# A place in the round for each engine's part of a step

**Trace summary.** One profiled execution on the slowest core, in us unless ns is written; L12 is line 12 of the kernel. 1 busy time (PEld: TensorE's weight loads), 2 busy tenths in 40 slices (PEclk: granted clock), 3 DMA queues, 4 the chain that ended last, 5 costly groups with the idle time before them and its releaser, 6 DMA issues.

```text
span 1560.1 us, 19371 instructions
## 1 busy us (share of the span) xinstructions
PE 1346.7 (86%) x6882; PEld 1071.7 (69%) x6882; DVE 1037.2 (66%) x2284; ACT 830.2 (53%) x1345; POOL 313.9 (20%) x377
## 2 busy tenths in 40 slices
PE   4586988989899997989889898999979898898936
PEld 3465667866688676876678666886768767786626
DVE  4554577676786667675776767866776757866365
ACT  3423357554566447554475545664475545655246
POOL 1300223012310224001230123102240023301010
PEclk9987999999999999999999999999999999999958
DMA  8401624127232344127141272323441271321202
GB/s 283 68 1 41 204 54 94 61 65 240 35 87 75 129 134 82 41 75 239 25 94 61 65 240 36 87 75 127 136 82 41 75 249 28 82 62 54 75 17 65
DMA packets 61904, 147.54 MB, mean 95 GB/s; under 512 B 4720, under 2 KB 21232, under 8 KB 61680
## 3 DMA queue, kind: packets, MB, share of 16 engines
q1 hardware_dynamic: 45424, 112.75, 21.3%
q0 software_dynamic: 16384, 33.56, 12.5%
HBM read 142.09 MB, written 4.19 MB: 94 GB/s over the span
## 4 chain that ended last, share of the span: by engine, by line
PE 65%; DVE 17%; ACT 8%; POOL 4%; issue 3%; DMA 3%; SPq 0%; DVEq 0%; ACTq 0%; POOLq 0%
PE acc_q L1160 7%; PE acc_p L988 7%; PE acc_p L986 7%; PE acc_p L987 7%; PE tr_q L986 5%; PE tr_q L987 5%; PE tr_q L988 5%; PE acc_q L1246 5%; PE tr_q L995 3%; DVE ub L821 3%; PE tr_q L1153 2%; DMA conv<-in_adj_t 2%; POOL rr L451 2%; DVE stat L766 2%; PE tr_p L995 2%
## 5 line engine op out<-in xcount | busy, mean ns | idle before, releaser
L986 PE MATMUL acc_p<-adj_hi,y_lo 128*128 128x512 f32 x512 | 206.4, 403 | 21.9 <-DVE adj_lo L795 21.9
L988 PE MATMUL acc_p<-adj_hi,y_hi 128*128 128x512 f32 x512 | 202.2, 395 | 0.0
L987 PE MATMUL acc_p<-adj_lo,y_hi 128*128 128x512 f32 x512 | 202.0, 395 | 0.0
L886 DVE TENSOR_TENSOR a_f<-a_f,row_in 128x512 f32<-128x512 f32 x128 | 93.9, 740 | 131.6 <-ACT a_f L634 131.6
L634 ACT ACTIVATE a_f<-tr_q 128x512 f32<-128x512 f32 x128 | 76.4, 597 | 175.5 <-PE tr_q L1153 175.4
L1246 PE MATMUL acc_q<-h,pt 128*128 128x128 f32 x1024 | 136.1, 283 | 0.2 <-DVE xb L975 0.2
L1246 PEld LDWEIGHTS acc_q<-h,pt 128*128 128x128 f32 x1024 | 128.3, 197 | 3.5 <-DVE xb L975 0.5
L1160 PE MATMUL acc_q<-a_f,msg 128*128 128x512 f32 x256 | 129.5, 592 | 0.0
L986 PEld LDWEIGHTS acc_p<-adj_hi,y_lo 128*128 128x128 f32 x512 | 97.7, 191 | 41.2 <-issue 21.8
L986 PE MATMUL tr_q<-conv_in,w_lo 128*128 128x512 f32 x208 | 117.9, 567 | 0.0
L475 POOL TENSOR_TENSOR nmax<-em,minus 128x1 f32<-128x1 f32 x64 | 33.7, 526 | 406.3 <-ACT em L678 406.3
(11 more groups left out here) (246 smaller groups left out, 3213.0 us busy)
## 6 DMA issues: line engine op xcount, KB each, us to landing
adj_in<-in_adj_t SPq DMA_DIRECT2D x64, 512.0 KB, 6.9
row_in<-in_adj_t SPq DMA_DIRECT2D x64, 512.0 KB, 3.8
conv<-in_adj_t POOLq DMA_DIRECT2D x64, 512.0 KB, 5.7
row_in<-in_adj SPq DMA_DIRECT2D x64, 512.0 KB, 3.7
xb<-in_x SPq DMA_DIRECT2D x8, 512.0 KB, 5.2
out<-xb SPq DMA_DIRECT2D x16, 256.0 KB, 5.3
stage_w<-in_wpack SPq DMA_DIRECT2D x1, 1856.0 KB, 17.3
stage_c<-in_cpack SPq DMA_DIRECT2D x1, 832.0 KB, 6.4
```

Source lines behind the costliest of these rows:

```text
L886: dve.tensor_tensor(a, a, row_in[:, slot, fs(s % 2)], ALU.mult).then_inc(a_m_ok.sem, 1)
L986: pe.matmul(dst, l_lo, r_hi, start=first, stop=False)
L987: pe.matmul(dst, l_hi, r_lo, start=False, stop=False)
L988: return pe.matmul(dst, l_hi, r_hi, start=False, stop=last)
```

**Starting point.**

| what | value |
|---|---|
| time, median of 3 | 1563.14 us (1555.98 to 1568.62) |
| time of the profiled execution | 1561.91 us |
| its span | 1560.1 us |
| granted TensorE clock, mean | 0.955 |
| busy: PE, DVE, ACT, POOL | 1346.7, 1037.2, 830.2, 313.9 us |
| chain that ended last: PE, DVE, ACT | 65%, 17%, 8% |

**Computes.**

```python
h = relu(layernorm(x)); x = x + L0(h, adj)     # silu(rmsnorm((eps*h + adj@h)@W1 + b1))@W2 + b2, 512 hidden
h = relu(layernorm(x)); x = x + L1(h, adj)     # h@W.T, then three hops curr = (adj/rowsum)@curr, weighted sum, leaky relu
h = relu(layernorm(x)); x = x + L2(h)          # 1x1 conv, 17-tap conv, A = exp(-dist(s)) (1024x1024), A@msg, GRU cell
h = relu(layernorm(x)); x = x + L3(h, adj)     # softmax over exp(leaky(adj*(s2 + s1))), where adj > 0, times h
```

**Change tried.** WHEN has new numbers for all steps. A new table, LATER, adds to the number of a step on one engine alone, and each engine has its own sorted list. The sums may pass a round's end, and the number of rounds follows the largest of them. The steps with n = 0 and 1 to 8 are p_load and p_fetch of the eight blocks; 43, 44, 47, 51 and 56 are p_z of blocks 0 to 4; 49 is the first p_silu, 53 and 58 are the first two p_turn.

```diff
 WHEN = [
-    10, 15, 92, 92, 97, 127, 127, 127, 144, 217, 217, 247, 254, 290, 303, 311, 335, 181, 181, 181, 200, 207,
-    216, 165, 226, 271, 272, 273, 276, 276, 277, 277, 277, 277, 277, 277, 277, 278, 278, 283, 285, 285, 286,
-    287, 287, 287, 288, 289, 289, 289, 290, 291, 291, 292, 294, 295, 298, 298, 303, 304, 304, 304, 304, 304,
...
+    384, 314, 338, 338, 341, 347, 424, 482, 485, 16, 28, 28, 28, 30, 73, 136, 197, 22, 27, 164, 170, 197, 206,
+    65, 206, 220, 261, 240, 268, 249, 284, 262, 287, 272, 287, 287, 274, 298, 279, 304, 307, 286, 292, 310, 312,
+    62, 294, 332, 62, 313, 302, 335, 84, 306, 320, 310, 340, 87, 311, 346, 327, 311, 347, 164, 314, 348, 327,
...
+LATER = dict(
+    tensor={53: 33, 58: 35, 64: 33, 70: 32, 76: 8, 82: 8, 86: 2, 89: 6, 93: 19, 94: 79, 106: 20, 109: 24, 116:
...
+    vector={17: 69, 18: 73, 23: 159, 27: 21, 29: 12, 31: 6, 36: 8, 38: 12, 41: 14, 42: 8, 46: 10, 50: 15, 55:
...
+    scalar={21: 9, 22: 15, 23: 174, 24: 25, 25: 13, 33: 1, 45: 232, 48: 232, 52: 218, 57: 223, 63: 147, 69: 140,
...
+    gpsimd={},
+    sync={318: 419, 345: 334})
 assert len(WHEN) == len(CHAIN)
-BODY = [(WHEN[n] // ROUND,) + CHAIN[n] for n in sorted(range(len(CHAIN)), key=lambda n: (WHEN[n] % ROUND, -WHEN[n], n))]
-LAST = max(WHEN) // ROUND
+BODY, LAST = {}, 0
+for engine, shift in LATER.items():
+    when = [WHEN[n] + shift.get(n, 0) for n in range(len(CHAIN))]
+    BODY[engine] = [(when[n] // ROUND,) + CHAIN[n] for n in sorted(range(len(CHAIN)), key=lambda n: (when[n] % ROUND, -when[n], n))]
+    LAST = max(LAST, max(when) // ROUND)
...
-        def walk(eng, steps):
+        def walk(eng, engine, steps):
             for i in range(B + LAST):
-                for lag, name, *args in BODY:
+                for lag, name, *args in BODY[engine]:
                     if name in steps and 0 <= i - lag < B:
                         steps[name](i - lag, *args)
```

More of the change, by code:

```diff
@@ L127 @@
 WHEN = [
[17 rows of a table removed]
-assert len(WHEN) == len(CHAIN)
-BODY = [(WHEN[n] // ROUND,) + CHAIN[n] for n in sorted(range(len(CHAIN)), key=lambda n: (WHEN[n] % ROUND, -WHEN[n], n))]
-LAST = max(WHEN) // ROUND
[17 rows of a table added]
+LATER = dict(
+    tensor={53: 33, 58: 35, 64: 33, 70: 32, 76: 8, 82: 8, 86: 2, 89: 6, 93: 19, 94: 79, 106: 20, 109: 24, 116:
+        13, 119: 5, 180: 7, 194: 30, 197: 55, 199: 47, 202: 50, 204: 45, 207: 45, 209: 41, 212: 43, 214: 52,
+        217: 42, 245: 2, 276: 2, 285: 11, 287: 13, 296: 14, 298: 15},
+    vector={17: 69, 18: 73, 23: 159, 27: 21, 29: 12, 31: 6, 36: 8, 38: 12, 41: 14, 42: 8, 46: 10, 50: 15, 55:
+        16, 61: 16, 67: 19, 73: 4, 80: 2, 94: 62, 95: 73, 96: 73, 126: 3, 129: 4, 139: 139, 140: 126, 182: 6,
+        184: 5, 187: 5, 189: 3, 192: 3, 244: 3, 246: 242, 247: 243, 251: 23, 253: 26},
+    scalar={21: 9, 22: 15, 23: 174, 24: 25, 25: 13, 33: 1, 45: 232, 48: 232, 52: 218, 57: 223, 63: 147, 69: 140,
[5 rows of a table added]
+    gpsimd={},
+    sync={318: 419, 345: 334})
+assert len(WHEN) == len(CHAIN)
+BODY, LAST = {}, 0
[3 more added lines that the diff above has]
+    LAST = max(LAST, max(when) // ROUND)
 def build(nc, x, adj, adj_t, wpack, vpack, l3pack, cpack, cols, out):
@@ L411, in q_out @@
                              xb[b % XB][:, hb(f), :]).then_inc(out_sent[b % XB].sem, 16)
-            walk(sp, dict(p_load=p_load, p_fetch=p_fetch, q_row=q_row, q_out=q_out))
+            walk(sp, "sync", dict(p_load=p_load, p_fetch=p_fetch, q_row=q_row, q_out=q_out))
             for n in range(XB):
@@ L475, in q_att @@
                     pool.tensor_tensor(nmax[:, i:i + 1], em[:, i:i + 1], minus[:, :], ALU.mult).then_inc(nmax_ok.sem, 1)
-            walk(pool, dict(p_setup=p_setup, p_ln=ln, q_ln=ln, p_dacc=p_dacc, p_sq=p_sq, q_split=q_split, q_ht32=q_ht32,
+            walk(pool, "gpsimd", dict(p_setup=p_setup, p_ln=ln, q_ln=ln, p_dacc=p_dacc, p_sq=p_sq, q_split=q_split, q_ht32=q_ht32,
                             q_gru=q_gru, q_att=q_att))
@@ L690, in q_turn @@
                 act.activation(pt[:, n % 2, :], late[0], ACT.Copy).then_inc(pt_ok.sem, 1)
-            walk(act, dict(p_setup=p_setup, p_ln=ln, p_adj=p_adj, p_agg=p_agg, p_sq=p_sq, p_gate=p_gate, p_turn=p_turn,
+            walk(act, "scalar", dict(p_setup=p_setup, p_ln=ln, p_adj=p_adj, p_agg=p_agg, p_sq=p_sq, p_gate=p_gate, p_turn=p_turn,
                            p_hop=p_hop, p_out=p_out, q_ht=q_ht, q_s=q_s, q_conv1=q_conv1, q_msg=q_msg, q_ker=q_ker,
@@ L976, in q_out @@
                 last.then_inc(out_ok.sem, 1)
-            walk(dve, dict(p_setup=p_setup, p_ln=ln, p_adj=p_adj, p_deg=p_deg, p_agg=p_agg, p_gate=p_gate, p_silu=p_silu, p_x1=p_x1,
+            walk(dve, "vector", dict(p_setup=p_setup, p_ln=ln, p_adj=p_adj, p_deg=p_deg, p_agg=p_agg, p_gate=p_gate, p_silu=p_silu, p_x1=p_x1,
                            p_hop=p_hop, p_out=p_out, q_ln=ln, q_ht=q_ht, q_s=q_s, q_ker=q_ker, q_split=q_split, q_y=q_y, q_nmp=q_nmp,
@@ L1247, in q_edge @@
                 last.then_inc(edge_done.sem, 1)
-            walk(pe, dict(p_setup=p_setup, p_prod0=p_prod0, p_eps=p_eps, p_deg=p_deg, p_prod=p_prod, p_z=p_z, p_turn=p_turn, p_w2=p_w2,
+            walk(pe, "tensor", dict(p_setup=p_setup, p_prod0=p_prod0, p_eps=p_eps, p_deg=p_deg, p_prod=p_prod, p_z=p_z, p_turn=p_turn, p_w2=p_w2,
                           p_hop=p_hop, p_out=p_out, q_ht=q_ht, q_s=q_s, q_msg=q_msg, q_ker=q_ker,
```

**Effect.** New time over old: 0.9911, so faster.

The changed kernel takes 1548.58 us (1544.9 to 1554.64, median of 7). Its ratio to the kernel before is 0.9911, with a 95% interval of 0.9883 to 0.9939: faster by 0.9%, where 2.2% was forecast. The profiled execution took 1550.43 us, and its span is 1548.6 us against 1560.1 us.

The account below looks back on a forecast made before the run. The matmul engine was taken to bound the kernel; 39 us saved in 1020, some 45 us over the overlapped stretch, with 10 us given back: 1563 - 45 + 10 = 1528 us, range 1485 to 1575 us.

Parts of the forecast that it names:

- 60% of the MLP's 49.0 us of waits goes: Matmul engine's waits in the first MLP, 49.0 us of 1020 us: about 60% (29 us) expected to go.
- 10 of the other 43.8 us go: Matmul engine's waits outside the first MLP, 43.8 us in the same 1020 us: 10 us expected to go.
- 10 us given back by the rearranged queues: New waits that the rearranged queues make, expected to cost 10 us of the saving.
- SyncE's queue holds x up: Slower case: x loaded behind five adjacency blocks, each of eight batches waiting 9 us, only 35 us saved, giving 1600 us.

**Why the prediction was right in direction and wrong in reason and size.**

The prediction expected the matmul engine (PE) to wait less, and had no term for its clock. The direction came true by a cause that it did not name, which is luck. It forecast 1528 us; the kernel took 1548.58 us, 0.9% less than before (ratio 0.9911, 0.9883 to 0.9939).

**The main cause.** The gain is TensorE's clock: with the new orders it falls less often, in the first layer's MLP and behind it. (In the MLP, PE does three steps for each of eight blocks: p_z, the product with W1; p_turn, a transpose; p_w2, the product with W2.) Over the six full rounds, from the second batch's first p_z to the last batch's, PE ran at half clock for 47.8 us before and for 10.2 us after. PE's busy time over the span fell by 18.5 us for the same 6882 matmuls, while its idle time rose by 7 us.

What the falls cost is read from rounds of the same order. In the old order an MLP takes 33.7 us with the clock up through the fourth p_w2, and up to 35.3 us without; the stretch of the third layer's distance matmuls (q_ker) takes 33.3 us with the clock up and 34.4 to 36.0 us without. In these two parts the falls cost 11.5 us of six rounds before and 3.2 us after, a difference of 8.3 us, and the six rounds became 8.5 us shorter. The order by itself moved little: a round in which the clock never fell took 178.5 us in the old order (with the idle matmuls of the next paragraph) and 177.7 to 179.3 us in the new. Whole executions agree, though only two can be compared: one of the old order with a mean granted clock of 0.961, the highest it shows, took 1554.88 us, and one of the new order with 0.961, its lowest, took 1554.64 us.

The clock was also held up on purpose. With the old order on every engine, and PE's waits in the MLP filled with nine matmuls by zeros per batch, it held through the eighth block's p_z and the fourth p_w2 in every overlapped MLP, and the kernel took 1550.28 us (ratio 0.9930, 0.9903 to 0.9957, against 0.9911 for the change). Of the 10.8 us that its six rounds gained, 4.6 us lie in the MLPs, where the fill acts. The others lie behind them, where the clock fell less too, without a fill there; why is not shown.

Outside the rounds the head took 2.5 us more and the rest 5.4 us less. PE's time at half clock changed the same way there (37.5 to 47.8 us, and 58.2 to 44.4 us), but no run tested that.

The Trainium skill, on the page "TensorE: Matmul & The Clock Gate", section "A second HAM failure mode: psum-queue depth-cycling", describes a matmul engine that idles briefly and often between groups and so loses and regains its clock. The trace of the old order agrees in kind: in each overlapped MLP p_z waits three times for a PSUM half, for at most 1.94 us, and the clock goes from 1.00 to 0.50 and back. In the new order p_z waits three times as well, for at most 1.41 us, and the clock stays at 1.00.

**When the low clock costs.** It costs where the fourth block's p_w2 runs in it, since VectorE adds the finished blocks (p_x1) before its next activation (p_silu) and stops for that matmul: 1.76 us in the batch looked at. In the old order an MLP with the clock low there takes 34.6 to 35.3 us and one without 33.7 us. A low clock a few microseconds later costs little or nothing. With the change made but one step of GpSimd (the first nmax of the softmax) put back to its old place, it fell there in five of seven MLPs, and the full rounds' MLPs stayed at 32.6 to 32.8 us and the time at 1547.89 us. In the old order with the nine idle matmuls one MLP with such a fall took 34.2 instead of 33.7 us.

**"60% of the MLP's 49.0 us of waits goes": this step failed.** These are PE's waits in the first MLP between 370 and 1390 us, and they became 54.7 us. The prediction read the numbers of the table as distances. p_z at 310, 312, 332 and p_turn 33 places later looked like room for other work. But a number only ranks the steps of an engine's list. Sorted, PE's p_z, p_turn and p_w2 stand in the same order before and after; among them, up to the eighth p_z, only two steps of the other batch (q_rep) moved by a block. With the order the same, each p_z still waits for the round trip over ScalarE, GpSimd and VectorE on one of two buffers. When VectorE no longer waited for GpSimd's two steps of that trip, in the changed kernel with the norm's scaling left out, the wait for ub fell from 33.5 to 13.5 us and the time to 1525.28 us. That is 23 us, more than the change won.

**"10 of the other 43.8 us go": failed as well.** In the same stretch the other waits of PE were 44.6 us after. The sum of PE's waits there is 99.3 against 92.8 us.

**"10 us given back by the rearranged queues": right in kind, with its size near.** The head took 2.5 us more. The stretch from the last distance matmul (q_ker) to the next batch's p_z took 5.3 us more over six rounds. The order itself does shorten the MLP, to 32.8 us against 33.7 us for the old order with the clock held up. That is 196.7 against 202.7 us in six rounds, and this stretch takes most of it back.

**"SyncE's queue holds x up" (the way to 1600 us): this did not happen.** VectorE waits for x once, at the start, for 12.3 us, and begins its first layer norm no later than before (12 against 13 us into the span); no later batch waits for x.

**What stays open.** Why the clock falls in the old order and seldom in the new, at nearly equal idle time, is not shown. At the eighth block's p_z it fell in five of seven MLPs where that wait was 1.94 us (the kernel before, and again with the GpSimd step alone moved ahead), and in none where it was at most 1.41 us (the change, and the change with that step back) or 0.79 us (the old order with the idle matmuls). But with the two q_rep steps moved on PE's list in the old order the wait was 1.93 to 1.95 us too, and the clock fell at it in none of the seven; it fell elsewhere in the same MLPs. So the length of this one wait does not decide it. Which of the new lists brings the wait from 1.94 to 1.40 us was not found: moving q_rep on PE alone, in either kernel, cost 30 us and more, because the other engines' lists did not go along.

**What to carry to other kernels.**

A rank in a static schedule is not a time: sort the list first, and count only what truly changes place against the same engine's neighbours. Where an engine waits for a round trip over few buffers, shortening the trip pays and reordering hardly does. And when a matmul engine waits often, look at its clock in windows of a few microseconds: filling a wait with idle matmuls can pay, as long as none of them stands ahead of a signal that another engine waits for. Look at the clock of the whole round then, since a fall avoided in one place can turn up in another.

**What the hardware showed beyond that.**

GpSimd's one-column add for rr takes 0.18 to 0.19 us in half of its 64 cases in the kernel before. It takes 0.95 to 1.20 us in the 21 cases in which it starts beside a VectorE custom operation with two SBUF inputs (row_in and urep, or row_in and pre). GpSimd in the kernel before:

```profile
599.61 0.18 POOL L449 TENSOR_TENSOR me<-ms,rms_eps 128x1 f32<-128x1 f32 x1 [1.05 <-ACT conv L528]
...
602.53 1.20 POOL L449 TENSOR_TENSOR me<-ms,rms_eps 128x1 f32<-128x1 f32 x1 [2.10 <-ACT conv L528]
```

The custom operation ran from 602.46 to 603.68 us, and the add ended at 603.73 us, 0.05 us behind it, as in all 21 cases. The Trainium skill, "GPSIMD Engine Reference", section "8. Key points", says that the two engines share their way to SBUF and that VectorE instructions with two SBUF inputs contend with GpSimd. These rows agree. The add lies in the round trip on which PE waits.
